# Layer norms of a four-layer transformer kernel: the centred tile computed by TensorE instead of subtracted by VectorE

## The chip, the cores and the metric

The kernel runs on one core of one Trainium2 chip. Its time is the device time of one execution in microseconds. Three runs of the kernel before gave 1905.07, 1906.73 and 1909.92 us; the median is 1906.73 us.

## The reference

Sixteen sequences of 128 tokens with 256 channels pass through four layers, one after the other: an RWKV block (32 heads of 8), a perceiver-style cross attention (16 heads of 16, RMS norm), a decoder block (self attention, cross attention, MLP) and a second RWKV block. All is in float32. The part that matters here is the layer norm:

```
def _ln(x, w, b, eps=1e-05):          # RWKV blocks, twice in each; the decoder's three are the same
    m = x.mean(-1, keepdims=True)
    v = ((x - m) ** 2).mean(-1, keepdims=True)
    return (x - m) / jnp.sqrt(v + eps) * w + b
```

Over 16 sequences that is 16 x 2 norms in the first RWKV layer, 16 x 3 in the decoder and 16 x 2 in the second RWKV layer: 112 norms with a mean. The perceiver's 16 RMS norms have no mean and are not touched. The group norm inside RWKV (over heads of 8) has code of its own and is not touched either.

## The kernel before

Channels lie on partitions and tokens on the free axis: a tile of one sequence is [128 partitions, 2 channel tiles, 128 tokens], 256 elements in a partition. A loop over a layer (`Fori`, rounds 1 to 3, round 0 written out before it) works on four sequences at once, called streams 0 to 3, each with buffers of its own (`xin`, `X`, `xc`, `sq`, `sd`, `rs`, `arena`). There are four such loops, one to a layer, and four rounds in each. Activations go to memory between layers (`between`).

Each engine has its own program with its instructions in a fixed order. `in_turns` mixes the steps of the four streams by the digits in `TURNS`; every `yield` in a stream's program ends a step, and the same step of a stream comes at the same turn on each engine. An engine takes its instructions strictly in order, so an instruction that waits holds back all behind it on that engine, other streams' too. The waits are on semaphores: `filled` counts PSUM tiles that TensorE (PE) has finished, `act_took` and `dve_took` count tiles that ScalarE (ACT) and VectorE (DVE) have read; `full(...)` and `done(...)` give the counts. `BankRing` hands out the eight PSUM banks in the order of the tiles; `tiles_of` says for each tile how many banks it takes and which engine ("A" or "V") frees it. `fill` on PE waits until the former holders of a bank are freed.

A layer norm is three tiles, so three steps, over four engines:

1. PE, `norm` at line 728: two matmuls with the constant `mean` (every element 1/256) as the stationary operand and the two channel tiles of x streaming: each output row is the mean of each token, [128, 128] (tile `mean{i}`). DVE, `norm` at line 1288, subtracts it from both channel tiles into `xc` (the subtraction is line 1291). ACT, `norm` at line 1064, squares `xc` into `sq`.
2. PE: two matmuls with `sq` as the stationary operand and a single column streaming give the variance, one value per token (tile `var{i}`). ACT adds eps into `sd`; POOL (GpSimd, line 1624) raises it to -0.5 into `rs`.
3. PE, line 723: a transpose of `rs`, broadcast over all rows (tile `scale{i}`). DVE multiplies `xc` by it (line 1297); ACT applies weight and bias.

All matmuls go through the helper `mm`, so its line 702 stands for most of PE's work in the profile, and all ACT work is at line 1062. One float32 matmul shows as two MATMUL records, each with a weight load (PEld) of its own: the 80 norms that read `X` with two matmuls each make 320 records, the 32 that read `xin` 128. In RWKV, DVE's other work is the recurrence (lines 1350 and 1361), the state product (1367), the group norm (1373, 1377, 1381, 1385) and residuals (1393, 1406); in the decoder the masked scores (1524, 1526), the row maximum and its subtraction (1515, 1517), and a small mask term (1501). POOL adds the masks (1685, 1688).

Of the kernel before, what the change touches and what calls it, by code (L numbers as in the profile page):

```python
# [22 lines left out]
ALU = mybir.AluOpType  # L23
# [30 lines left out]
def _columns(fields):  # L54
# [6 lines left out]


CONST, CONST_W = _columns([
    ("mean", P), ("ident", P), ("down", 2 * RH), ("all", 2 * P), ("head_mean", P), ("by_head", RH), ("up", 2 * P),
    ("maskcol", 1), ("eps5", 1), ("eps6", 1), ("even", 1), ("odd", 1), ("mhalf", RH)])
LIN = NC_ * C
RWKV, RWKV_W = _columns(
# [17 lines left out]
def _constants():  # L85

    p = np.arange(P)[:, None]
    m = np.arange(P)[None, :]
    s = np.arange(RH)[None, :]
    part = {  # L90
        "mean": np.full((P, P), 1.0 / C),
        "down": np.concatenate([s == P // S8 * c + p // S8 for c in range(2)], 1),
        "all": np.concatenate([m % RH == P // S8 * c + p // S8 for c in range(2)], 1),
        "up": np.concatenate([p % RH == P // S8 * c + m // S8 for c in range(2)], 1),
        "head_mean": (p % RH == m % RH) / S8, "by_head": (p % RH == s) / S8,
        "ident": p == m,
        "maskcol": np.where(p % SLOT == HD, MASKED, 0.0),
        "eps5": np.full((P, 1), 1e-5), "eps6": np.full((P, 1), 1e-6),
        "mhalf": np.full((P, RH), -0.5),
        "even": (p // HD % 2 == 0) / 4.0, "odd": (p // HD % 2 == 1) / 4.0,  # L100
    }
    return np.concatenate([np.asarray(part[k], np.float32) for k in CONST], 1)
# [66 lines left out]
def tiles_of(loop, add):  # L169


    def norm(i, mean=True):
        if mean:
            add(f"mean{i}", 1, "V")
            yield
        add(f"var{i}", 1, "A")
        yield
        add(f"scale{i}", 1, "V")
        yield

    def rwkv():
        yield from norm(0)
        add("mix", 1, "A")
        yield
        for f in range(5):
            add(f"maa.{f}", 1, "V")
            if f % 2:
                yield
        yield
        add("k", 1, "A")  # L190
        add("td1", 1, "A")
        yield
        add("v", 1, "A")
        add("td2", 1, "A")
        yield
        add("r", 1, "A")
        add("g", 1, "V")
        yield
        add("bonus", 1, "V")
        for c in range(2):  # L200
            for j in range(4):
                add(f"vb.{c}.{j}", 1, "V")
                if j % 2:
                    yield
        add("y", 1, "V")
        yield
        add("gmean", 1, "V")
        yield
        add("gvar", 1, "A")
        yield  # L210
        add("gscale", 1, "V")
        yield
        add("wo", 1, "V")
        yield
        yield from norm(1)
        add("fk", 1, "A")
        add("fr", 1, "A")
        yield
        add("fv", 1, "V")
        yield  # L220

    def softmax(a):
        add(f"byq{a}", 1, "V")
        yield
        add(f"ctx{a}", 1, "A")
        yield
        add(f"o{a}", 1, "V")
        yield

    def mlp():  # L230
        for n in range(HID // P // 4):
            add(f"hid.{n}", 1, "A")
        yield
        add("down", 1, "V")
        yield

    def perceiver():
        for h in range(2):
            add(f"pq{h}", 1, "A")
        yield  # L240
        for t in range(TQ):
            add(f"pk{t}", 1, "A")
        yield
        for b in range(GB):
            add(f"pv{b}", 1, "V")
        yield
        for b in range(GB):
            for u in range(2):
                add(f"ps{b}.{u}", 4, "V")
                yield  # L250
            add(f"pm{b}", 1, "V")
            yield
            for u, engine in enumerate("AV"):
                add(f"pt{b}.{u}", 4, "A")
                yield
                add(f"pc{b}.{u}", 1, engine)
            yield
        yield from softmax(0)
        yield from norm(0, mean=False)
        yield from mlp()  # L260

    def decoder():
        for a in range(2):
            yield from norm(a)
            add(f"dq{a}", 1, "A")
            add(f"dk{a}", 1, "A")
            add(f"dv{a}", 1, "V")
            yield
            for b in range(GB):
                add(f"ds{a}.{b}", 4, "V")  # L270
                yield
                yield
                for u in range(2):
                    add(f"dt{a}.{u}", 2, "A")
                    yield
                add(f"dc{a}.{b}", 1, "A")
                yield
            yield from softmax(a)
        yield from norm(2)
        yield from mlp()  # L280

    return {RWKV0: rwkv, RWKV1: rwkv, PERCEIVER: perceiver, DECODER: decoder}[loop]()
# [62 lines left out]
def build_program(nc, x_in, ctx_in, state_in_, pmask_in, cross_in, ltor_in, const_in, rwkv0_in, perc_in, dec_in,  # L345
                  rwkv1_in, between, out):
    ring = BankRing()
    with ExitStack() as ctx:
# [322 lines left out]
        def _(pe):  # L671
# [10 lines left out]
            def fill(h, q, name, banks=1, inputs=()):  # L682


                fixed = isinstance(h.it, int)
                counts = {}
                for tile in inputs:
                    latest(Place(h.loop, h.it).at(h.it, h.ahead), tile, q.s, counts)


                for it in ([h.it] if fixed else [2, 1]):
                    for loop, then, s, tile in ring.former[h.loop, it + h.ahead, q.s, name]:
                        now = Place(loop, then) if fixed or loop != h.loop else Place(loop, h.it).at(h.it, then - it)

                        if s != q.s or (loop, then) == (h.loop, it + h.ahead):
                            latest(now, tile, s, counts)
                for (took, _), (_, count, now) in counts.items():
                    pe.wait_ge(*took(now, count - 1))
                return tile_of(h, q, name, banks)
# [28 lines left out]
            def norm(h, q, i, n, mean=True, inputs=(), src=None):  # L728

                if mean:  # L730
                    o = fill(h, q, f"mean{i}", inputs=inputs)
                    for c in range(NC_):
                        m = mm(o[:, 0:N], const("mean"), (q.X if src is None else src)[:, c], start=(c == 0), stop=(c == 1))
                    m.then_inc(q.filled.sem, 1)
                    yield
                o = fill(h, q, f"var{i}")
                pe.wait_ge(*q.squared(h, n))
                by_token(o[:, 0:1], q.sq, const("mean")[:, 0:1]).then_inc(q.filled.sem, 1)
                yield
                o = fill(h, q, f"scale{i}")  # L740
                pe.wait_ge(*q.inverted(h, i))
                all_rows(o[:, 0:N], q.rs[:, 0:1], 1).then_inc(q.filled.sem, 1)
                yield
# [316 lines left out]
        def _(act):  # L1060
# [2 lines left out]

            def norm(h, q, i, weight, bias, dst, mean=True):
                if mean:
                    act.wait_ge(*done(h, q, f"mean{i}"))
                f(q.sq[:, :, :], q.xc[:, :, :], ACT.Square).then_inc(q.squared.sem, 1)
                if mean:
                    yield
                act.wait_ge(*full(h, q, f"var{i}"))  # L1070
                f(q.sd[:, 0:1], tile_of(h, q, f"var{i}")[:, 0:1], ACT.Identity,
                  bias=const("eps5" if mean else "eps6", w=1)).then_inc(q.act_took.sem, 1)
                yield
                if bias is not None:
                    act.wait_ge(*done(h, q, f"scale{i}"))
                    for c in range(NC_):
                        m = f(dst(c), dst(c), ACT.Identity, bias=bias(c), scale=weight(c))
                    m.then_inc(q.normed.sem, 1)
                yield
# [205 lines left out]
        def _(dve):  # L1285
            V = nc.vector

            def norm(h, q, i, dst, mean=True, src=None):
                if mean:
                    dve.wait_ge(*full(h, q, f"mean{i}"))  # L1290
                    V.tensor_tensor(q.xc[:, :, :], (q.X if src is None else src)[:, :, :],  # L1291
                                    wide(tile_of(h, q, f"mean{i}")[:, 0:N], NC_),
                                    ALU.subtract).then_inc(q.dve_took.sem, 1)
                    yield
                yield
                dve.wait_ge(*full(h, q, f"scale{i}"))
                V.tensor_tensor(dst, q.xc[:, :, :], wide(tile_of(h, q, f"scale{i}")[:, 0:N], NC_),  # L1297
                                ALU.mult).then_inc(q.dve_took.sem, 1)

# [544 lines left out]
```

## Time and profile before

| | before |
|---|---|
| median of three runs | 1906.73 us |
| the profiled execution, its own time | 1910.12 us |
| its span, first to last instruction | 1908.3 us |
| granted TensorE clock, mean | 0.936 |
| PE busy, matmul records | 1662.8 us (87%), 16416 |
| DVE busy | 1107.3 us (58%) |
| ACT busy | 851.6 us (45%) |
| POOL busy | 517.9 us (27%) |

Busy shares are means over four loops that differ. A record's duration on PE includes the time through the array, so neighbours overlap; the pace of a dense run of matmuls is read from the starts of two groups and the number of records between them. The first RWKV loop fills about 25 to 440 us of the span, the perceiver 440 to 870, the decoder 870 to 1400 and the second RWKV loop 1400 to 1908, with the streams of neighbouring layers overlapping at the joints.

### The profile page before, as it was taken

The page shows a single profiled execution, that of the slowest core. Times are in us where ns is not written, and L with a number is a line of the kernel's source. Part 1 is how long each engine was busy: PE and PEld are TensorE (multiplying, and loading weights), DVE is VectorE, ACT ScalarE, POOL GpSimd, SP SyncE. Part 2 cuts the span into 40 slices and gives each one's busy share as a digit, 9 for nine tenths or more (in the row PEclk, how much of TensorE's full clock was granted, in tenths as well). Part 3 has the DMA queues.
Part 4 walks back from the last instruction along what each step waited for, and adds up shares of the span by engine and source line. Part 5 has one row for each costly group of instructions (what it writes and reads, how often), then busy time and mean ns, then how long its engine had stood idle before and what let it go on. Part 6 is the DMA issues. An engine that isn't in the chain of part 4 may idle for free.

```text
span 1908.3 us, 44551 instructions
## 1 busy us (share of the span) xinstructions
PE 1662.8 (87%) x16416; PEld 1465.2 (77%) x16416; DVE 1107.3 (58%) x2214; ACT 851.6 (45%) x2059; POOL 517.9 (27%) x484
## 2 busy tenths in 40 slices
PE   4999898989899998998889879889888879898988
PEld 3787787868788887887778778778777667686877
DVE  2957666584534243444765755755754656758385
ACT  2344333434354554554455445455554333343433
POOL 1525242430000000002432522522522314334151
PEclk9899898989999999998999989989999789898999
DMA  4000000000300000000200000000000000000000
GB/s 162 1 22 4 20 7 8 19 15 21 121 14 28 14 28 14 10 25 9 79 9 29 4 12 27 4 12 23 1 9 7 4 13 10 8 18 7 18 2 12
DMA packets 33317, 40.64 MB, mean 21 GB/s; under 512 B 7776, under 2 KB 32480, under 8 KB 32608
## 3 DMA queue, kind: packets, MB, share of 16 engines
q1 hardware_dynamic: 33120, 37.76, 6.0%
q8 instruction: 154, 2.52, 0.6%
q14 instruction: 43, 0.35, 0.1%
HBM read 29.36 MB, written 8.39 MB: 20 GB/s over the span
## 4 chain that ended last, share of the span: by engine, by line
PE 64%; DVE 13%; issue 12%; ACT 5%; POOL 4%; DMA 1%; DVEq 1%; SPq 0%; POOLq 0%; ACTq 0%
PE ps L702 60%; ACT arena L1062 3%; PE ps L1023 3%; DVE arena L1350 2%; POOL arena L1634 2%; DVE arena L1361 1%; POOL arena L1688 1%; DVE arena L1517 1%; DVE mx L1515 1%; DVE arena L1465 1%; ACT sq L1062 1%; DVE arena L1329 1%; PE ps L887 1%; DVE X L1427 1%; PE ps L723 1%
## 5 line engine op out<-in xcount | busy, mean ns | idle before, releaser
L702 PE MATMUL ps<-arena,wa 128*128 128x128 f32 (+3 forms) x3968 | 521.7, 292 | 22.1 <-ACT arena L1062 9.3
L702 PEld LDWEIGHTS ps<-arena,wa 128*128 128x128 f32 (+3 forms) x3968 | 476.6, 198 | 51.1 <-issue 15.1
L702 PE MATMUL ps<-arena,wb 128*128 128x128 f32 (+3 forms) x3584 | 473.2, 291 | 20.9 <-POOL arena L1649 6.2
L702 PEld LDWEIGHTS ps<-arena,wb 128*128 128x128 f32 (+3 forms) x3584 | 427.4, 197 | 51.2 <-issue 22.9
L1062 ACT ACTIVATE arena<-ps 128x256 f32<-128x256 f32 (+5 forms) x480 | 260.7, 558 | 402.8 <-PE ps L702 294.9
L1624 POOL TENSOR_TENSOR rs<-sd,cst 128x1 f32<-128x1 f32 x128 | 83.8, 655 | 1004.8 <-ACT sd L1062 1004.8
L1361 DVE TENSOR_TENSOR_SCAN arena<-arena 128x256 f32<-128x256 f32 x256 | 192.1, 750 | 8.8
L702 PE MATMUL ps<-arena 128*32 128x128 f32 (+2 forms) x3584 | 144.9, 300 | 17.2 <-issue 6.2
L702 PEld LDWEIGHTS ps<-arena 128*32 128x32 f32 (+1 forms) x3584 | 110.1, 145 | 42.5 <-issue 29.9
L1634 POOL TENSOR_TENSOR arena<-arena 128x256 f32<-128x256 f32 x160 | 131.1, 838 | 37.3 <-DVE arena L1329 34.4
L1062 ACT ACT_TABLE_LOAD x106 | 136.0, 1283 | 8.6 <-issue 3.6
L702 PEld LDWEIGHTS ps<-cst,sq 128*128 128x128 f32 x640 | 88.6, 200 | 52.2 <-issue 31.6
L702 PE MATMUL ps<-cst,sq 128*128 128x1 f32 (+1 forms) x640 | 93.2, 254 | 33.3 <-ACT sq L1062 18.9
L1062 ACT ACTIVATE arena<-ps,wb 128x128 f32<-128x128 f32 x224 | 68.8, 371 | 106.3 <-DVE arena L1456 62.2
L1062 ACT ACTIVATE sq<-xc 128x256 f32<-128x256 f32 x128 | 52.8, 412 | 134.1 <-DVE xc L1291 117.6
L1350 DVE TENSOR_TENSOR arena<-arena,ps 128x254 f32<-128x254 f32 x256 | 102.7, 401 | 15.4 <-PE ps L702 13.8
L1653 POOL TENSOR_TENSOR arena<-arena 128x1024 f32<-128x1024 f32 x32 | 75.6, 2364 | 127.0 <-DVE arena L1361 127.0
L1297 DVE TENSOR_TENSOR arena<-xc,ps 128x256 f32<-128x256 f32 x112 | 46.7, 417 | 100.1 <-PE ps L723 100.0
L1023 PE MATMUL ps<-cst,arena 128*128 128x128 f32 x512 | 79.4, 307 | 24.0 <-DVE arena L1517 14.7
L1062 ACT ACTIVATE arena<-arena,wa 128x128 f32<-128x128 f32 x160 | 70.1, 486 | 58.6 <-DVE arena L1297 58.5
L1517 DVE TENSOR_TENSOR arena<-arena,mx 128x1024 f32<-128x1024 f32 x64 | 90.0, 1407 | 2.2
L1023 PEld LDWEIGHTS ps<-cst,arena 128*128 128x128 f32 x512 | 66.2, 159 | 30.0 <-issue 22.9
(106 smaller groups left out, 2156.2 us busy)
## 6 DMA issues: line engine op xcount, KB each, us to landing
between<-X SPq DMA_DIRECT2D x48, 128.0 KB, 1.7
xin<-between SPq DMA_DIRECT2D x48, 128.0 KB, 2.0
wa<-in_dec SPq DMA_DIRECT2D x1, 4369.0 KB, 14.5
cin<-in_ctx SPq DMA_DIRECT2D x32, 128.0 KB, 2.7
wb<-in_perc SPq DMA_DIRECT2D x1, 3723.0 KB, 18.9
wa<-in_rwkv SPq DMA_DIRECT2D x1, 2672.0 KB, 9.6
wb<-in_rwkv SPq DMA_DIRECT2D x1, 2672.0 KB, 9.6
xin<-in_x SPq DMA_DIRECT2D x16, 128.0 KB, 2.0
```

The source lines that it names most:

```text
L702: return pe.matmul(o, lhsT, rhs, start=start, stop=stop, skip_group_check=True)
L723: return pe.transpose(o, per_token.to_broadcast([P, P]), const("ident"))
L887: m = pe.transpose(o[:, t], ca[:, t], const("ident"))
L1023: m = pe.transpose(o[:, n // 4, (n % 4) * T:(n % 4 + 1) * T], q.tt[:, NH // 2 * u + n, :], const("ident"))
L1062: return nc.scalar.activation(o, i, fn, **kw)
L1297: V.tensor_tensor(dst, q.xc[:, :, :], wide(tile_of(h, q, f"scale{i}")[:, 0:N], NC_), ALU.mult).then_inc(q.dve_took.sem, 1)
L1350: V.tensor_tensor(q.kv[c][:, 2 * j:2 * j + 2].rearrange("p j (b t) -> p j b t", b=GB)[:, :, :, 1:T], by_row(q.kk[h.loop][:, c])[:, :, 0:T ...
L1361: m = V.tensor_tensor_scan(both, q.ws[:, c].rearrange("p g t -> p (g t)"), both, 0.0, ALU.mult, ALU.add)
L1517: V.tensor_tensor(half(q.tt, u), half(q.tt, u), inner(half(q.mx, u), T), ALU.subtract).then_inc(q.s_sub.sem, 1)
L1624: G.tensor_tensor(q.rs[:, 0:1], q.sd[:, 0:1], const("mhalf", w=1), ALU.pow).then_inc(q.inverted.sem, 1)
L1634: G.tensor_tensor(rows(q.xf[n]), rows(q.tmp[n % 2]), q.xap[:, :, 1:T + 1], ALU.add).then_inc(q.xf_ready.sem, 1)
L1653: G.tensor_tensor(q.kv[0], q.kv[0], wide(q.rr[:, 0], S8), ALU.mult).then_inc(q.r_state[0].sem, 1)
```

## The change

The constants get two more 128x128 blocks: `centre` (identity minus 1/256) and `minus` (-1/256). The tile `mean{i}` now holds the centred x for both channel tiles, [128, 2, 128], in its one PSUM bank, from four matmuls instead of two. ACT waits for that tile itself, squares it out of PSUM into `sq`, then copies it into `xc`; the copy frees the bank. DVE's subtraction is gone; DVE's multiplication waits for the `scale` tile as before and now also for ACT's copy. Line numbers move by 3 to 5.

```
--- before.py
+++ after.py
@@ -61,7 +61,7 @@
 
 
 CONST, CONST_W = _columns([
-    ("mean", P), ("ident", P), ("down", 2 * RH), ("all", 2 * P), ("head_mean", P), ("by_head", RH), ("up", 2 * P),
+    ("mean", P), ("centre", P), ("minus", P), ("ident", P), ("down", 2 * RH), ("all", 2 * P), ("head_mean", P), ("by_head", RH), ("up", 2 * P),
     ("maskcol", 1), ("eps5", 1), ("eps6", 1), ("even", 1), ("odd", 1), ("mhalf", RH)])
 LIN = NC_ * C
 RWKV, RWKV_W = _columns(
@@ -88,7 +88,7 @@
     m = np.arange(P)[None, :]
     s = np.arange(RH)[None, :]
     part = {
-        "mean": np.full((P, P), 1.0 / C),
+        "mean": np.full((P, P), 1.0 / C), "centre": (p == m) - 1.0 / C, "minus": np.full((P, P), -1.0 / C),
         "down": np.concatenate([s == P // S8 * c + p // S8 for c in range(2)], 1),
         "all": np.concatenate([m % RH == P // S8 * c + p // S8 for c in range(2)], 1),
         "up": np.concatenate([p % RH == P // S8 * c + m // S8 for c in range(2)], 1),
@@ -171,7 +171,7 @@
 
     def norm(i, mean=True):
         if mean:
-            add(f"mean{i}", 1, "V")
+            add(f"mean{i}", 1, "A")
             yield
         add(f"var{i}", 1, "A")
         yield
@@ -728,9 +728,12 @@
             def norm(h, q, i, n, mean=True, inputs=(), src=None):
 
                 if mean:
-                    o = fill(h, q, f"mean{i}", inputs=inputs)
-                    for c in range(NC_):
-                        m = mm(o[:, 0:N], const("mean"), (q.X if src is None else src)[:, c], start=(c == 0), stop=(c == 1))
+                    fill(h, q, f"mean{i}", inputs=inputs)
+                    o = pair(h, q, f"mean{i}")
+                    for d in range(NC_):
+                        for c in range(NC_):
+                            m = mm(o[:, d], const("centre" if c == d else "minus"), (q.X if src is None else src)[:, c],
+                                   start=(c == 0), stop=(c == 1))
                     m.then_inc(q.filled.sem, 1)
                     yield
                 o = fill(h, q, f"var{i}")
@@ -1063,10 +1066,12 @@
 
             def norm(h, q, i, weight, bias, dst, mean=True):
                 if mean:
-                    act.wait_ge(*done(h, q, f"mean{i}"))
-                f(q.sq[:, :, :], q.xc[:, :, :], ACT.Square).then_inc(q.squared.sem, 1)
-                if mean:
-                    yield
+                    act.wait_ge(*full(h, q, f"mean{i}"))
+                    f(q.sq[:, :, :], pair(h, q, f"mean{i}"), ACT.Square).then_inc(q.squared.sem, 1)
+                    f(q.xc[:, :, :], pair(h, q, f"mean{i}"), ACT.Copy).then_inc(q.act_took.sem, 1)
+                    yield
+                else:
+                    f(q.sq[:, :, :], q.xc[:, :, :], ACT.Square).then_inc(q.squared.sem, 1)
                 act.wait_ge(*full(h, q, f"var{i}"))
                 f(q.sd[:, 0:1], tile_of(h, q, f"var{i}")[:, 0:1], ACT.Identity,
                   bias=const("eps5" if mean else "eps6", w=1)).then_inc(q.act_took.sem, 1)
@@ -1287,13 +1292,11 @@
 
             def norm(h, q, i, dst, mean=True, src=None):
                 if mean:
-                    dve.wait_ge(*full(h, q, f"mean{i}"))
-                    V.tensor_tensor(q.xc[:, :, :], (q.X if src is None else src)[:, :, :],
-                                    wide(tile_of(h, q, f"mean{i}")[:, 0:N], NC_),
-                                    ALU.subtract).then_inc(q.dve_took.sem, 1)
                     yield
                 yield
                 dve.wait_ge(*full(h, q, f"scale{i}"))
+                if mean:
+                    dve.wait_ge(*done(h, q, f"mean{i}"))
                 V.tensor_tensor(dst, q.xc[:, :, :], wide(tile_of(h, q, f"scale{i}")[:, 0:N], NC_),
                                 ALU.mult).then_inc(q.dve_took.sem, 1)
```

The order in which PE's programs stand does not change, but every group of mean matmuls is longer. This is PE's row in the steady part of the first RWKV loop, from one stream's second norm (`X,cst`) through recurrence output (`arena,cst 32x256`), a variance (`cst,sq 128x1`), the next stream's norm, a group mean (`arena,cst 128x128`) to a `scale` tile (L723), before:

```order
L702 MATMUL ps<-X,cst 128x128 x2
L702 MATMUL ps<-arena,wa 128x128 x8
L702 MATMUL ps<-arena,cst 32x256 x8
L702 MATMUL ps<-cst,sq 128x1 x2
L702 MATMUL ps<-X,cst 128x128 x2
L702 MATMUL ps<-arena,cst 128x128 x2
L723 MATMUL ps<-cst,rs 128x128
```

The same place on PE after the change:

```order
L702 MATMUL ps<-X,cst 128x128 x4
L702 MATMUL ps<-arena,wa 128x128 x8
L702 MATMUL ps<-arena,cst 32x256 x8
L702 MATMUL ps<-cst,sq 128x1 x2
L702 MATMUL ps<-X,cst 128x128 x4
L702 MATMUL ps<-arena,cst 128x128 x2
L723 MATMUL ps<-cst,rs 128x128
```

Two float32 matmuls become four in both norms; nothing else moves.

ACT's row at that place, before (`arena<-st` places a state column, `sq<-arena` is the square of the group norm):

```order
L1062 ACTIVATE arena<-st 128x2
L1062 ACTIVATE sq<-xc 128x256
L1062 ACTIVATE sd<-ps,cst 128x1
L1062 ACTIVATE arena<-st 128x2
L1062 ACTIVATE sq<-xc 128x256
L1062 ACTIVATE sq<-arena 128x256
L1062 ACTIVATE arena<-arena,wa 128x128 x2
```

and after:

```order
L1065 ACTIVATE arena<-st 128x2
L1065 ACTIVATE sq<-ps 128x256
L1065 ACTIVATE xc<-ps 128x256
L1065 ACTIVATE sd<-ps,cst 128x1
L1065 ACTIVATE arena<-st 128x2
L1065 ACTIVATE sq<-ps 128x256
L1065 ACTIVATE xc<-ps 128x256
L1065 ACTIVATE sq<-arena 128x256
L1065 ACTIVATE arena<-arena,wa 128x128 x2
```

The copy `xc<-ps` stands directly behind each square, ahead of whatever other streams ask of ACT next; the number of ACT_TABLE_LOAD in the whole row is 54 before and after.

DVE's row in the steady part of the decoder loop, from a residual (L1427) through another stream's row maximum and subtraction to the norm, before:

```order
L1427 SCALAR_TENSOR_TENSOR X<-ps,wa,X 128x128 x2
L1420 REGISTER_ALU
L1515 TENSOR_REDUCE mx<-arena 128x8
L1517 TENSOR_TENSOR arena<-arena,mx 128x1024
L1501 TENSOR_SCALAR arena<-mc 128x128
L1290 REGISTER_ALU
L1291 TENSOR_TENSOR xc<-X,ps 128x256
L1515 TENSOR_REDUCE mx<-arena 128x8
L1517 TENSOR_TENSOR arena<-arena,mx 128x1024
```

and after:

```order
L1430 SCALAR_TENSOR_TENSOR X<-ps,wa,X 128x128 x2
L1423 REGISTER_ALU
L1518 TENSOR_REDUCE mx<-arena 128x8
L1520 TENSOR_TENSOR arena<-arena,mx 128x1024
L1504 TENSOR_SCALAR arena<-mc 128x128
L1518 TENSOR_REDUCE mx<-arena 128x8
L1520 TENSOR_TENSOR arena<-arena,mx 128x1024
```

The subtraction and its wait are gone from between two streams' softmax work.

## Rows read from the trace of the kernel before

**Rows 1.** Page, part 1: busy time, share and count of each engine.
```profile
PE 1662.8 (87%) x16416; PEld 1465.2 (77%) x16416; DVE 1107.3 (58%) x2214; ACT 851.6 (45%) x2059; POOL 517.9 (27%) x484
```
**Rows 2.** Page, part 4: the chain that ended last, share by engine.
```profile
PE 64%; DVE 13%; issue 12%; ACT 5%; POOL 4%; DMA 1%; DVEq 1%; SPq 0%; POOLq 0%; ACTq 0%
```
**Rows 3.** Loops by stretch: us, PE PEld DVE ACT POOL busy, clock, DMA, GB/s.
```profile
25.00:440.00 415.00, 371.39 (x3081) 319.42 (x3082) 283.55 (x648) 165.64 (x460) 155.70 (x173) 0.91 0.04 12
450.00:820.00 370.00, 346.82 (x4225) 310.58 (x4227) 153.06 (x290) 174.40 (x347) 7.71 (x14) 0.98 0.10 33
870.00:1400.00 530.00, 448.61 (x4825) 404.59 (x4824) 329.90 (x494) 275.37 (x636) 192.99 (x108) 0.95 0.06 19
1470.00:1885.00 415.00, 360.07 (x2951) 306.56 (x2951) 273.93 (x617) 160.91 (x436) 145.03 (x161) 0.90 0.04 10
```
**Rows 4.** PE over time, 1882 to 1892: start, us, tile, count.
```profile
1882.67 5.60 PE L702 MATMUL ps<-arena,wb 128*128 128x128 f32 x48
1888.20 0.43 PE L702 MATMUL ps<-cst,rs 128*32 128x128 f32 x8
1888.56 0.71 PE L702 MATMUL ps<-X,cst 128*128 128x128 f32 x4
1889.11 2.84 PE L702 MATMUL ps<-arena,wb 128*128 128x128 f32 x24
```
**Rows 5.** The same view, 306 to 317, where the clock is low.
```profile
306.18 0.66 PE L702 MATMUL ps<-cst,rs 128*32 128x128 f32 x8 [2.85 <-DVE rs L1381]
...
307.50 1.22 PE L702 MATMUL ps<-X,cst 128*128 128x128 f32 x4
308.51 3.62 PE L702 MATMUL ps<-arena,wa 128*128 128x128 f32 x16
```
**Rows 6.** Stretch 306.2 to 315, columns as in rows 3.
```profile
306.20:315.00 8.80, 8.80 (x60) 6.97 (x60) 5.43 (x11) 0.97 (x4) 2.58 (x2) 0.62 0.13 32
```
**Rows 7.** VectorE's subtraction, line 1291: count and ns min/median/max.
```profile
L1291 DVE TENSOR_TENSOR xc<-X,ps x80: 394/420/423, 102.5 to 1893.2; 128x256 f32<-128x256 f32 x80
L1291 DVE TENSOR_TENSOR xc<-xin,ps x32: 414/421/423, 21.3 to 1813.2; 128x256 f32<-128x256 f32 x32
```
**Rows 8.** ScalarE's groups by shape: count, busy us, mean ns, idle before.
```profile
L1062 ACT ACTIVATE arena<-ps 128x256 f32<-128x256 f32 x256 | 96.4, 382 | 219.4 <-PE ps L702 188.7 <-PE ps L893 30.5
...
L1062 ACT ACTIVATE sq<-xc 128x256 f32<-128x256 f32 x128 | 52.8, 412 | 134.1 <-DVE xc L1291 117.6 <-DVE xc L1427 16.0
```
**Rows 9.** Over time, all engines: a norm that nothing hides, 1892.3 to 1895.2.
```profile
1892.47 0.71 PE L702 MATMUL ps<-X,cst 128*128 128x128 f32 x4 [0.18 <-DVE X L1393]
...
1893.22 0.42 DVE L1291 TENSOR_TENSOR xc<-X,ps 128x256 f32<-128x256 f32 x1 [0.80 <-PE ps L702]
...
1893.67 0.42 ACT L1062 ACTIVATE sq<-xc 128x256 f32<-128x256 f32 x1 [0.99 <-DVE xc L1291]
...
1894.23 0.58 PE L702 MATMUL ps<-cst,sq 128*128 128x1 f32 x4 [0.58 <-ACT sq L1062]
```
**Rows 10.** The chain of waits, 306 to 328: start, us, what.
```profile
306.18 8.89 PE ps L702 x60
...
315.19 0.43 DVE arena L1377
...
315.64 0.42 ACT sq L1062
...
316.95 5.20 PE ps L702 x52
```
**Rows 11.** The chain of waits in the decoder, 1235 to 1240.
```profile
1237.30 0.22 DVE arena L1501
1237.51 0.34 DVE xc L1291
```
**Rows 12.** Who PE waited for: us in total, times, longest.
```profile
PE ps L702 <- ACT sq L1062: 22.7, 37, 2.2
...
PE ps L723 <- POOL rs L1624: 20.8, 11, 4.2
```
**Rows 13.** DMA issues: KB each, us from issue to landing.
```profile
wa<-in_rwkv SPq DMA_DIRECT2D x1, 2672.0 KB, 9.6
```

More of the change, by code:

```diff
@@ L63 @@
 CONST, CONST_W = _columns([
-    ("mean", P), ("ident", P), ("down", 2 * RH), ("all", 2 * P), ("head_mean", P), ("by_head", RH), ("up", 2 * P),
+    ("mean", P), ("centre", P), ("minus", P), ("ident", P), ("down", 2 * RH), ("all", 2 * P), ("head_mean", P), ("by_head", RH), ("up", 2 * P),
     ("maskcol", 1), ("eps5", 1), ("eps6", 1), ("even", 1), ("odd", 1), ("mhalf", RH)])
@@ L90, in _constants @@
     part = {
-        "mean": np.full((P, P), 1.0 / C),
+        "mean": np.full((P, P), 1.0 / C), "centre": (p == m) - 1.0 / C, "minus": np.full((P, P), -1.0 / C),
         "down": np.concatenate([s == P // S8 * c + p // S8 for c in range(2)], 1),
@@ L173, in norm @@
         if mean:
-            add(f"mean{i}", 1, "V")
+            add(f"mean{i}", 1, "A")
             yield
@@ L730, in norm @@
                 if mean:
-                    o = fill(h, q, f"mean{i}", inputs=inputs)
-                    for c in range(NC_):
-                        m = mm(o[:, 0:N], const("mean"), (q.X if src is None else src)[:, c], start=(c == 0), stop=(c == 1))
+                    fill(h, q, f"mean{i}", inputs=inputs)
+                    o = pair(h, q, f"mean{i}")
+                    for d in range(NC_):
+                        for c in range(NC_):
+                            m = mm(o[:, d], const("centre" if c == d else "minus"), (q.X if src is None else src)[:, c],
+                                   start=(c == 0), stop=(c == 1))
                     m.then_inc(q.filled.sem, 1)
@@ L1065, in norm @@
                 if mean:
-                    act.wait_ge(*done(h, q, f"mean{i}"))
-                f(q.sq[:, :, :], q.xc[:, :, :], ACT.Square).then_inc(q.squared.sem, 1)
-                if mean:
+                    act.wait_ge(*full(h, q, f"mean{i}"))
+                    f(q.sq[:, :, :], pair(h, q, f"mean{i}"), ACT.Square).then_inc(q.squared.sem, 1)
+                    f(q.xc[:, :, :], pair(h, q, f"mean{i}"), ACT.Copy).then_inc(q.act_took.sem, 1)
                     yield
+                else:
+                    f(q.sq[:, :, :], q.xc[:, :, :], ACT.Square).then_inc(q.squared.sem, 1)
                 act.wait_ge(*full(h, q, f"var{i}"))
@@ L1289, in norm @@
                 if mean:
[L1290 to L1293, printed above, removed]
                     yield
@@ L1296, in norm @@
                 dve.wait_ge(*full(h, q, f"scale{i}"))
+                if mean:
+                    dve.wait_ge(*done(h, q, f"mean{i}"))
                 V.tensor_tensor(dst, q.xc[:, :, :], wide(tile_of(h, q, f"scale{i}")[:, 0:N], NC_),
```

## The prediction

> **What bounds the kernel now.** I read the page's busy line first, then the chain of waits, then the four loops as stretches, then single groups over time. The busy line has PE at 87%, DVE at 58% and ACT at 45% [rows 1]: TensorE is the fullest engine, and 1908.3 - 1662.8 = 245 us of the span are left to it. The chain says what those shares cannot, namely which work the end of the program really hangs on: 64% of it is PE, 13% DVE, 12% short unexplained gaps, 5% ACT, 4% POOL [rows 2]. The loops differ [rows 3]. The perceiver is nearly pure PE (347 of 370 us, clock 0.98) and has no norm with a mean. The RWKV loops have PE at 89% and 87%, DVE at 68% and 66%, and the lowest clock, 0.91 and 0.90; the decoder has PE at 85%, DVE at 62%, ACT at 52%, clock 0.95. So the change takes time from an engine that holds 13% of the chain and gives more than it takes to the one that holds 64%. That is the whole argument; the rest is its size.
>
> **PE: two more float32 matmuls in each of 112 norms.** Two matmuls are four MATMUL records, so 448 records. In a dense run at the full clock 48 records take 1888.20 - 1882.67 = 5.53 us, 0.115 each; the four of a norm take 1889.11 - 1888.56 = 0.55 us, 0.1375 each with the switch from the group before [rows 4]. The switch is paid once per group, so an added record costs 0.115. At the low clock the four of a norm take 308.51 - 307.50 = 1.01 us and not 0.55 [rows 5], in a stretch whose granted clock is 0.62 after PE had stood still for 2.85 us [rows 5, 6]. So a norm's four added records cost 0.46 us at 2.4 GHz and about 0.9 at 1.2 GHz. With the span's mean granted clock of 0.936 the total is 448 x 0.115 / 0.936 = 55 us of PE time. Of PE's time, how much sets the end? The chain spends 64% of the span on PE; a record on the chain lengthens it in full. 55 x 0.64 = +35 us. Lower bound: a record added just before a stall is swallowed by it, down to 0. Upper bound: all of it on the path, 55.
>
> The clearest place is the RWKV stretch from 306: the chain runs through 8.89 us of PE without a break [rows 10], and both norm groups that the order shows there lie inside it. In it DVE's subtraction and ACT's square do not appear: PE has other work until the variance is due. There the change brings +0.9 to +1.4 us and no gain.
>
> **DVE: 112 subtractions gone.** 80 x 0.420 + 32 x 0.421 = 47.1 us of DVE time [rows 7]. By DVE's share of the chain, 0.13 x 47.1 = -6.1 us. A place where it counts: in the decoder the subtraction stands behind another stream's softmax and the chain does pass through it, 0.34 us [rows 11]. Bounds: 0 (all hidden) to -47.
>
> **ACT: 112 copies added, squares read PSUM.** A 128x256 operation out of PSUM takes 0.382 us, the square out of SBUF 0.412 [rows 8]. The copies are 112 x 0.382 = 42.8 us, the squares save 112 x 0.03 = 3.4. By ACT's 5% of the chain: +2.0 us. What hides the copy is ACT's idle time, 55% of the span; it has no one waiting for it soon, as DVE needs `xc` only two tiles later: the wait that the change adds there, ahead of the multiplication, is over by then, because the copy ended before the variance was even begun, so nothing queued on DVE behind it is held. Without that cover, the next ACT instruction (the group norm's square in the RWKV order shown, or a residual stream's state copy) starts 0.38 us late. Bounds: 0 to +43. The bank of the tile is now freed by ACT's copy, and no longer held until DVE comes to it behind its other work; before the copy come only the four matmuls and the square.
>
> **A norm that nothing hides.** Near the end PE waits for its own norm: mean at 1892.47, variance at 1894.23, 1.76 us [rows 9]. After: the four extra records take the group from 0.71 to 1.17 us, one handoff (0.04) and one square (0.39) follow, then the 0.14 that PE takes to start: 1892.47 + 1.17 + 0.04 + 0.39 + 0.14 = 1894.21. The step saved and the matmuls added cancel. So the change gains only where the subtraction was late in DVE's queue, and PE stood waiting for it.
>
> **Start.** The constants grow by 256 columns, 128 partitions of 4 bytes: 128 KB in the queue ahead of the first weights, which land at 9.6 us for 2672 KB [rows 13]: 128 / 2672 x 9.6 = +0.5 us.
>
> **Clock.** With as many stalls and more matmuls between them, PE's granted clock should rise slightly. The 1.2 GHz time is 2 x (1 - 0.936) x 1908 = 244 us; half of that, 122 us, is what the clock costs. I take back one twentieth, -6 us. Bounds: +12 (a tenth more of it, if stalls fall worse) to -50 (below).
>
> **Sum.** +35 - 6.1 + 2.0 + 0.5 - 6 = +25 us on the profiled execution's 1910.1 (span 1908.3 and 1.8 around it): 1935.5. That execution lies 3.4 us above the median of the runs, so the predicted median is 1932.
>
> **A rule beside this sum.** The Trainium skill, "Trainium Kernel Development and Optimization", Best Practices, says to judge the distance from the limit by how busy weight loading is, and not by the busy share of matmuls. By that rule PE would be at 77% and not at 87% here [rows 1], and the stalls that can swallow added matmuls would be larger; it speaks for the second rival below, and the row bears it out in part, since the busy records overlap.
>
> **Rivals.**
> 1. *The clock pays (ends faster).* Place: RWKV loops and decoder. The perceiver's granted clock is 0.98, the RWKV loops' 0.91 and 0.90, the decoder's 0.95 [rows 3]. If the added matmuls shorten PE's stalls so far that these loops come up to 0.98, the clock gives back 830 x (0.98 - 0.905) + 530 x 0.03 = 78 us of PE time, 50 on the chain; the net is 35 - 6 + 2 + 0.5 - 50 = -18, a median of 1888. It decides from 32 us returned on, a mean clock near 0.955 in the RWKV loops. For it: the stretch of 0.62 stands right behind a stall [rows 5, 6]. Against: those stalls come from DVE's recurrence and reciprocal, which stay. The Trainium skill, "TensorE: Matmul & The Clock Gate", What's actually happening, has activity releasing the throttle; by that, a return of some size is to be expected.
> 2. *Swallowed.* The added matmuls sit mostly before stalls, and the subtraction's queueing goes: PE waited 22.7 us for squares and 20.8 for the inverse deviation [rows 12]. If half of both goes, -22, and the PE share on the path is 50%, +27: with the small terms the net is about +2, a median of 1909. Against: the subtraction was in time in most places, and the largest waits for squares are the group norm's.
> 3. *Heavier.* All added PE time on the path (+55), half the copies too (+21), no clock return, nothing from DVE: +76, a median of 1983. Against: PE idles 13% of the span, and some norms stand before a wait.
>
> **Chances.** The forecast case, +8 to +45, has 0.58. Rival 1 has 0.15, rival 2 0.17 (0.14 within 0.3%, 0.03 just above), rival 3 0.10. Two measurements of this kernel can be told apart from about 0.3%, 5.7 us. So faster 0.15, same 0.14, slower 0.58 + 0.03 + 0.10 = 0.71. Range: down to 1901, which takes in the swallowed case and the near part of the first rival; up to 1957, which takes in the case that all added PE time is on the path and the other terms stand (55 - 6.1 + 2.0 + 0.5 = +51).
>
> **What the profile after would show.** PE records 16416 + 448 = 16864 (less any not recorded), PE busy up by about 50 us and its share still 87 to 88%; DVE busy near 1060, ACT near 891, table loads still 106. The norm groups with `X,cst` at x8, 1.0 us from their start to the next group's. The four perceiver rounds unchanged, 370 us for the stretch of rows 3: if that moves by more than 1 us, something other than the norms is at work. Each RWKV round (105 us in this trace) longer by 2 to 3 us; the decoder's by 2 to 3 of some 140. Wrong would be: the RWKV loops shorter with a clock above 0.95 (rival 1); a round's length unchanged with PE's waits for `sq` and `rs` gone (rival 2); ACT's copies in the chain of waits (rival 3).

## The result and the profile after

The changed kernel takes 1924.39 us (median of four runs, 1919.93 to 1928.36) against 1908.02 for the kernel before (median of four): a ratio of 1.0087, interval 1.006 to 1.0113, +16.4 us. Forecast were +25 us and 1932. On a second chip with more runs the same pair gave 1932.21 against 1914.64, ratio 1.0082 (1.0048 to 1.0116), +17.6. The sign, the engine that the cost comes from and the size within the range were right; +25 was half as much again as what came.

The page of the changed kernel, busy time as in [rows 1]:

```profile
PE 1703.3 (89%) x16864; PEld 1513.8 (79%) x16864; DVE 1066.6 (56%) x2102; ACT 881.1 (46%) x2171; POOL 518.7 (27%) x484
```

PE has its 448 records more and is 40.5 us busier; DVE is 40.7 us less busy, ACT 29.5 more. The last two are less than the forecast 47.1 and 39.4, which counted each record in full: neighbours overlap on an engine, so that a subtraction of 0.41 us held VectorE for 0.33 (below). The span grew by 9.8 us in this pair of executions (the fastest of the changed kernel's four), so of PE's 40 us some 31 came out of its idle time.

Groups of the changed kernel by shape, where [rows 8] had `sq<-xc` at 412 ns (columns: count, busy us, mean ns, idle before):

```profile
L702 PE MATMUL ps<-X,cst 128*128 128x128 f32 x640 | 97.6, 299 | 17.7 <-DVE X L1307 8.3 <-DVE X L1430 7.8 <-DVE arena L1353 0.8
L702 PE MATMUL ps<-xin,cst 128*128 128x128 f32 x256 | 36.4, 288 | 22.9 <-DVE wa L1562 19.7 <-issue 3.3
...
L1065 ACT ACTIVATE sq<-ps 128x256 f32<-128x256 f32 x112 | 42.3, 378 | 72.5 <-PE ps L702 71.4
L1065 ACT ACTIVATE xc<-ps 128x256 f32<-128x256 f32 x112 | 42.2, 377 | 0.0
```

Square and copy out of PSUM take what the neighbouring rows promised. ACT's wait before the square fell from 117.6 us to 71.4; by itself that shows no gain, since it is idle time of an engine that is busy for 46% of the span.

The norm that nothing hides, at the end, over time (compare [rows 9]):

```profile
1902.19 1.16 PE L702 MATMUL ps<-X,cst 128*128 128x128 f32 x8 [0.17 <-DVE X L1396]
...
1903.38 0.38 ACT L1065 ACTIVATE sq<-ps 128x256 f32<-128x256 f32 x1 [0.98 <-PE ps L702]
...
1903.91 0.58 PE L702 MATMUL ps<-cst,sq 128*128 128x1 f32 x4 [0.46 <-ACT sq L1065]
```

From the first mean matmul to the first variance matmul: 1.72 us, before 1.76, forecast 1.74. The step through VectorE and two more matmuls cost the same.

The decoder, where a norm stands among another stream's softmax, was one of the chain's places [rows 11]. One place in both kernels, first before, then after: it starts with the norm's matmuls on `X`, goes on to the transposes of the softmax (L1023, after L1026), and ends at the `scale` tile (L723).

```profile
1205.94 0.71 PE L702 MATMUL ps<-X,cst 128*128 128x128 f32 x4 [0.70 <-DVE X L1427]
...
1208.56 0.41 DVE L1291 TENSOR_TENSOR xc<-X,ps 128x256 f32<-128x256 f32 x1
1208.89 1.21 DVE L1524 TENSOR_TENSOR arena<-ps,ltor 128x1024 f32<-128x1024 f32 x1
...
1209.02 1.09 PE L1023 MATMUL ps<-cst,arena 128*128 128x128 f32 x8 [1.26 <-DVE xc L1291]
...
1217.46 0.45 PE L723 MATMUL ps<-cst,rs 128*128 128x128 f32 x1 [4.16 <-POOL rs L1624]
```

```profile
1207.05 1.16 PE L702 MATMUL ps<-X,cst 128*128 128x128 f32 x8 [0.70 <-DVE X L1430]
...
1209.67 1.21 DVE L1527 TENSOR_TENSOR arena<-ps,ltor 128x1024 f32<-128x1024 f32 x1
...
1209.76 1.07 PE L1026 MATMUL ps<-cst,arena 128*128 128x128 f32 x8 [0.45 <-DVE arena L1520]
...
1218.23 0.45 PE L723 MATMUL ps<-cst,rs 128*128 128x128 f32 x1 [4.14 <-POOL rs L1627]
```

Before, the transposes waited 1.26 us, until the subtraction freed their bank; from the norm's start to `scale` were 11.52 us. After, they wait 0.45 us for the softmax alone, and the way to `scale` is 11.18 us. The 0.45 us of added matmuls is swallowed by the wait, and the masked product (L1524, then POOL's mask sums, then `scale`) comes earlier by just the 0.33 us that the subtraction had held VectorE between 1208.56 and 1208.89. Here the change gains.

In this stretch of RWKV there is no such wait. The stretch of [rows 5, 10] in the changed kernel:

```profile
315.13 0.61 PE L702 MATMUL ps<-cst,rs 128*32 128x128 f32 x8 [2.85 <-DVE rs L1384]
...
316.40 2.08 PE L702 MATMUL ps<-X,cst 128*128 128x128 f32 x8
318.26 2.14 PE L702 MATMUL ps<-arena,wa 128*128 128x128 f32 x16
...
321.80 1.14 PE L702 MATMUL ps<-X,cst 128*128 128x128 f32 x8
322.78 0.61 PE L702 MATMUL ps<-arena,cst 128*128 128x128 f32 x4
```

The stall before it is the same 2.85 us, and the two norm groups take 1.86 and 0.98 us to the next group's start where they took 1.01 and 0.53 (307.50 to 308.51 and 313.92 to 314.45): +1.30 us, with a granted clock of 0.50 in the first of the two and 1.00 in the second, in both traces. The forecast was +0.9 to +1.4. The 16 records behind the first take 2.07 us here, at a granted clock of 0.90, and took 3.55 before, at 0.50: a good part of what one sees between two single traces is such luck.

### The profile page after: what moved, and what is told of

The parts are those of the page before. It is cut to its first block and busy times, and to the rows that moved or that the text cites. A ratio compares the mean times of both kernels' runs of the same rounds, so it can differ in the third digit from the quotient of the medians.

```text
span 1918.1 us, 45467 instructions
## 1 busy us (share of the span) xinstructions
PE 1703.3 (89%) x16864; PEld 1513.8 (79%) x16864; DVE 1066.6 (56%) x2102; ACT 881.1 (46%) x2171; POOL 518.7 (27%) x484
## 5 line engine op out<-in xcount | busy, mean ns | idle before, releaser
L702 PE MATMUL ps<-arena,wa 128*128 128x128 f32 (+3 forms) x3968 | 515.9, 290 | 21.1 <-ACT arena L1065 11.8
L702 PEld LDWEIGHTS ps<-arena,wa 128*128 128x128 f32 (+3 forms) x3968 | 470.5, 197 | 49.8 <-ACT arena L1065 14.0
L702 PEld LDWEIGHTS ps<-arena,wb 128*128 128x128 f32 (+3 forms) x3584 | 431.4, 199 | 45.2 <-issue 18.8
L1637 POOL TENSOR_TENSOR arena<-arena 128x256 f32<-128x256 f32 x160 | 131.6, 841 | 39.1 <-DVE arena L1332 37.5
L702 PE MATMUL ps<-X,cst 128*128 128x128 f32 x640 | 97.6, 299 | 17.7 <-DVE X L1307 8.3
L1353 DVE TENSOR_TENSOR arena<-arena,ps 128x254 f32<-128x254 f32 x256 | 102.5, 400 | 15.1 <-PE ps L702 14.1
L702 PEld LDWEIGHTS ps<-X,cst 128*128 128x128 f32 x640 | 83.7, 204 | 27.7 <-issue 16.8
L1065 ACT ACTIVATE sd<-ps,cst 128x1 f32<-128x1 f32 (+1 forms) x160 | 42.6, 266 | 127.0 <-PE ps L702 125.5
```

The costliest lines, as they stand in the source:

```text
L702: return pe.matmul(o, lhsT, rhs, start=start, stop=stop, skip_group_check=True)
L1065: return nc.scalar.activation(o, i, fn, **kw)
L1353: V.tensor_tensor(q.kv[c][:, 2 * j:2 * j + 2].rearrange("p j (b t) -> p j b t", b=GB)[:, :, :, 1:T], by_row(q.kk[h.loop][:, c])[:, :, 0:T ...
L1637: G.tensor_tensor(rows(q.xf[n]), rows(q.tmp[n % 2]), q.xap[:, :, 1:T + 1], ALU.add).then_inc(q.xf_ready.sem, 1)
```

## The experiments

**One part alone: TensorE's price, the worth of the rest.** The first kernel is the one before with the two matmuls added; the second is the changed one with two matmuls taken off: it leaves out the term that crosses the two channel tiles, so it computes another norm, and only its time is of use.

```
 # e1_pe_only, in TensorE's norm of the kernel before, after the two matmuls
+                    for c in range(NC_):
+                        m = mm(o[:, N:2 * N], const("mean"), (...)[:, c], start=(c == 0), stop=(c == 1))
 # e2_half_pe, in TensorE's norm of the changed kernel
-                        for c in range(NC_):
-                            m = mm(o[:, d], const("centre" if c == d else "minus"), (...)[:, c], ...)
+                        m = mm(o[:, d], const("centre"), (...)[:, d])
```

> The kernel before with two more matmuls in each of the 112 norms (the mean written a second time into the unused half of the tile's bank); VectorE still subtracts, ScalarE does what it did. Theory A (my sum: added TensorE time costs by its share of the chain, +35, the clock gives back 6, the subtraction is worth 6 and the copy costs 2): before +29 us, so about 13 us slower than the changed kernel. Theory B (swallowed: stalls take up more than half of the added matmuls and the subtraction was worth nothing): before +16 us, the same as the changed kernel within 4. Theory C (the subtraction in VectorE's queue was worth much more than 6): before +40 or more.

> The changed kernel with two matmuls in each norm instead of four: each channel tile is multiplied by the block 'centre' alone, the cross term with 'minus' is left out. TensorE's count of matmuls is that of the kernel before; subtraction gone, square and copy out of PSUM as in the change. It shows what the change is worth without its price on TensorE. Theory A: before -4 us (subtraction -6, copy +2), so 0.998. Theory B: before +0 to +2. Theory C: before -15 or more. The clock's theory (clock returns more than 20 us with added matmuls): the granted clock here stays at the 0.936 of before while the changed kernel has 0.94.

Measured: TensorE's part alone 1937.57 us, ratio 1.0128 (1.0101 to 1.0155), +24.3. Everything but TensorE's part 1911.83, ratio 0.9992 (0.9973 to 1.0012), -1.4: not to be told from nothing. Theory C falls. Theory A's +29 and -4 are each a little too large, B's +16 too small: the added 51.5 us of TensorE time (448 x 0.115) cost 47% of itself on the kernel before. By medians the parts don't add: 24.3 - 1.4 is 22.9, and the change came to 16 to 18. But each ratio is uncertain by 0.002 to 0.0035, that is 4 to 7 us, so it is not shown that they fail to add. The clock had its part, and against the expectation: the twelve runs without TensorE's added part had a mean granted clock of 0.930 and not the 0.936 expected, where the kernel before had 0.934 and the kernel with TensorE's part alone 0.936.

**One layer kind alone.** `tiles_of`, and the three `norm` functions, take the new way where the loop is in a tuple and the old way elsewhere.

```
+CENTRED = (DECODER,)          # e3; (RWKV0, RWKV1) in e4
-            add(f"mean{i}", 1, "A")
+            add(f"mean{i}", 1, "A" if loop in CENTRED else "V")
```

> The change in the decoder's three norms alone (48 of 112); the RWKV loops keep the subtraction. In the profile of the changed kernel the decoder's rounds took 138.8, 140.0, 139.2 us against 136.3, 143.4, 139.2 before, although 12 norms a round added 5.5 us of TensorE time. Theory A (a share of the chain everywhere): +25 x 48/112 = before +9 us at the most, +7 by the measured total. Theory D (the decoder's stalls behind VectorE's and GpSimd's softmax work swallow it all, and VectorE's relief pays the rest): before -2 to +2 us.

> The change in the two RWKV layers alone (64 of 112 norms); the decoder keeps the subtraction. In the changed kernel's profile a steady RWKV round took 3.6 and 4.2 us more (8 norms x 0.46 = 3.7 us of TensorE). Theory A: +16 x 64/112 = before +9 us. Theory D: the whole of the loss is here, 8 rounds x 2 to 4 us = before +16 us or more, the decoder's part being nothing.

Measured: decoder alone 1922.16 us, ratio 1.0033 (1.0009 to 1.0058); RWKV alone 1916.21, ratio 1.0016 (0.9995 to 1.0037). By the totals theory D does badly twice: it wanted nothing for the decoder and +16 for RWKV. Theory A's +7 to +9 fits the decoder's ratio, and its +9 is too much for RWKV's. The single runs scatter: the decoder variant's twelve lay between 1909.71 and 1931.45, and 29 runs of the kernel before, on that chip, between 1907.02 and 1923.15. They go with their granted clock: pooled over all kernels, each about its own mean, 0.01 of clock goes with 13 us (correlation -0.79). But the decoder variant's mean clock was 0.934, that of the kernel before too, so the clock does not explain its longer total. The traces tell more by stretches, one trace to each variant. In the decoder variant's trace three steady decoder rounds took 419.3 us (four traces of the kernel before have a mean of 422.8), while its perceiver, which no kernel here changes, took 426.9, at this clock:

```profile
486.40:913.30 426.90, 398.38 (x4768) 357.76 (x4764) 172.70 (x332) 207.06 (x410) 19.17 (x22) 0.96 0.09 29
913.30:1332.60 419.30, 369.19 (x3977) 337.54 (x3978) 245.05 (x351) 230.75 (x546) 147.29 (x84) 0.96 0.07 21
```

So that trace's excess is not in the decoder at all. Besides the perceiver, it lies in the second RWKV layer, which this variant leaves as it was too: two steady rounds took 223.3 us, and 215.0 to 217.2 in four traces of the kernel before. Totals and stretches do not agree here, and these two variants leave it open where the decoder's change costs its 6 us.

**The same kernels again, the copy doubled, the matmuls doubled.** The copy is made first into a buffer that no one reads; the mean is written three times instead of once.

```
 # e6_two_copies, in ScalarE's norm of the changed kernel
+                    f(q.junk[:, :, :], pair(h, q, f"mean{i}"), ACT.Copy)
 # e7_pe_twice, as e1 but
+                    for d in (1, 2):
+                        for c in range(NC_):
+                            m = mm(o[:, d * N:(d + 1) * N], const("mean"), (...)[:, c], ...)
```

> The changed kernel once more, unaltered, beside the two variants below on one chip. The single runs so far scatter with the granted clock: over all kernels pooled, 0.01 of clock goes with 13 us. Theory A with the clock apart: at equal clock the change costs +19 us, and its clock lies 0.005 above that of the kernel before, which gives 6 to 9 us back: the ratio is 1.006 to 1.009. If the clock gives nothing back, the clock is that of before within 0.002 and the ratio 1.010.

> The changed kernel with ScalarE's copy made twice, the first time into a buffer that no one reads: 112 x 0.38 = 43 us more for ScalarE, nothing else changed. Theory A (ScalarE holds 5% of the chain): changed kernel +2 us, not to be told from it. Theory E (the copy stands in front of what TensorE waits for next and costs by itself about 1 us in an RWKV round and more): changed kernel +8 to +16 us.

> The kernel before with four more matmuls a norm instead of two (the mean written three times, into 384 columns of the same bank): twice the added TensorE time of the first experiment, which came to +24 us for 448 records. If added TensorE time costs by a fixed share of it that lies on the path: +49 us. If stalls swallow the first part and then are used up, more: +60 to +75. If the clock goes on giving back: +40 to +45.

Measured: the changed kernel 1.0082, as told above, mean clock of its runs 0.938 where the kernel before had 0.932, as theory A had it; so the clock does give something back. Two copies 1936.83, ratio 1.0124 (1.0089 to 1.0159): 4.6 us above the changed kernel by medians, with intervals that overlap; the means differ by 5.7 us, give or take 6.3. The copy costs between nothing and about 12 us, and the experiment can't tell theory A's +2 from the +8 of theory E. Four more matmuls a norm 1982.66, ratio 1.0348 (1.0314 to 1.0382), +68: the first 448 records cost 24 us, the second 448 cost 44, that is 47% and then 85% of their TensorE time. The expectation's second line, swallowed first and then used up, is the one that holds.

**Further traces of both kernels.**

> The kernel before once more, for a second trace. The perceiver's steady rounds took 107.0 and 105.9 us in the first trace of before (10 us of them at 1.2 GHz) and 103.9 and 102.4 in that of the changed kernel (3 us), although no norm of it is changed. If that is the clock's phase and not the change, this trace may show either, and each us at 1.2 GHz goes with 0.4 to 0.5 us of a round.

> The kernel before, a third trace, to tell by stretches what the change does from what the granted clock does by itself. Two theories on the perceiver, which the change leaves alone but which took 420.4 and 419.1 us in two traces of before and 413.3 and 418.6 in two of the changed kernel (fourth to eighth store). F (the clock's phase, drawn anew in each execution): further traces of either kernel fall anywhere in 413 to 427, and the length goes with the granted clock. G (the change itself shifts the perceiver, since its streams enter it at other times): before stays at 419 to 421.

> The changed kernel, a third trace. Under F its perceiver stretch falls anywhere in 413 to 427; under G it stays at 413 to 419, below the kernel before. The steady RWKV rounds (second and third, together) 220 to 223 us against 212 to 215 before, by either theory; three decoder rounds 418 to 421 against 418 to 423.

> The kernel before, a fourth trace; as for the third: F says 413 to 427 us for the perceiver stretch, G says 419 to 421.

> The changed kernel, a fourth trace; F says 413 to 427 us for the perceiver stretch, G says 413 to 419. If both kernels' perceiver means over four traces differ by over 3 us, G has something; if by less, F stands.

The five single executions gave 1910.38, 1914.76 and 1914.24 us for the kernel before, 1925.49 and 1930.31 for the changed one. With them each kernel has four traces. Cut where the fourth stream of a round stores its result, and averaged; the time at 1.2 GHz is added up from each trace's clock record:

| stretch | before, us | after, us | difference | at 1.2 GHz before / after | matmuls alone (e1) | doubled (e7) |
|---|---|---|---|---|---|---|
| to the first round's end | 149.3 | 153.5 | +4.2 | 17.9 / 17.9 | 153.8 | 155.3 |
| RWKV, two steady rounds | 215.6 | 221.5 | +5.9 | 35.0 / 35.8 | 220.2 | 230.7 |
| joint to the perceiver | 123.0 | 121.6 | -1.4 | 18.8 / 17.7 | 124.0 | 126.4 |
| perceiver, four rounds | 419.3 | 414.8 | -4.5 | 24.7 / 19.8 | 416.3 | 426.9 |
| decoder, three rounds | 422.8 | 419.7 | -3.1 | 50.3 / 34.1 | 422.9 | 434.5 |
| decoder's end and second RWKV's start | 267.7 | 271.5 | +3.8 | 52.9 / 50.3 | 276.3 | 278.5 |
| second RWKV, two steady rounds | 216.5 | 224.3 | +7.8 | 34.1 / 39.3 | 223.8 | 232.7 |
| the rest | 96.4 | 98.8 | +2.4 | 14.5 / 17.3 | 98.6 | 99.5 |
| span | 1910.6 | 1925.7 | +15.1 | 248 / 232 | 1935.9 | 1984.6 |

The perceiver took 420.4, 419.1, 422.1, 415.5 us before and 413.3, 418.6, 413.7, 413.6 after; over all fourteen traces, variants included, its length follows its time at 1.2 GHz, from 413 us at 17 to 427 at 38. The means differ by 4.5 us and the low-clock times by 4.9, which at half speed is 2.5 us of TensorE work. By the mark set beforehand (over 3 us) theory G has something, but one trace of before lies at 415.5, among the changed kernel's, so the draw of the clock (F) is in it too. The two extremes of the kernel before:

```profile
488.70:910.80 422.10, 393.54 (x4754) 353.13 (x4750) 173.82 (x335) 205.94 (x407) 19.20 (x22) 0.96 0.09 30
```

```profile
491.40:906.90 415.50, 388.46 (x4754) 348.14 (x4750) 173.84 (x335) 205.92 (x407) 19.23 (x22) 0.98 0.09 30
```

The same program, the same records, 6.6 us apart with the clock at 0.96 and 0.98. In the expectations two ranges set for the kernel before were missed as well: its RWKV rounds took 215.7 and 218.9 us in the third and fourth traces (forecast 212 to 215) and its decoder 424.8 and 424.4 (418 to 423). In the decoder the difference is larger than the scatter: time at 1.2 GHz was 44 to 55 us in the four traces of before, 31 to 41 in those of after. A trace of each, the kernel before first:

```profile
903.10:1326.00 422.90, 360.33 (x3834) 326.37 (x3836) 258.01 (x387) 221.45 (x510) 147.60 (x84) 0.94 0.07 21
```

```profile
909.70:1327.60 417.90, 365.62 (x3976) 334.14 (x3975) 245.32 (x351) 231.10 (x546) 147.40 (x84) 0.96 0.07 21
```

Five us more of PE busy, 13 us less of VectorE, and a shorter stretch at a higher clock. The variants with more TensorE work in the decoder had 37.5 (e1), 37.5 (e3), 30.7 (e6) and 41.0 us (e7) at 1.2 GHz, the one without (e2) 54.6: the added work goes with a higher clock there. With the matmuls alone (e1) the decoder took 422.9 us and the kernel before 422.8, so that the added 16.6 us of matmuls cost nothing there even with the subtraction in place, with 13 us less at 1.2 GHz; that is a single trace. Another speaks against a clean rule: the RWKV variant (e4), whose decoder is that of before, had 41.0 us and the shortest stretch of all, 412.5. So the lower clock time in the decoder is measured, and that the added work is its only cause is not. The Trainium skill's rule that activity releases the throttle ("TensorE: Matmul & The Clock Gate", What's actually happening) agrees with the traces of both kernels in the decoder, and not with those in RWKV, where the low time stayed at 35 us in the first layer and rose from 34 to 39 in the second.

## Why the prediction was right, and where it was off

- **PE's chain share sets the price: right in kind.** TensorE's part alone was forecast at +35 (+29 with the clock) and came to +24. The order of the two figures is as argued: the engine that holds 64% of the chain got work, the one that holds 13% lost some.
- **The share is not one number.** This is the term that was mis-sized. 64% was laid over all 112 norms, and over the whole kernel it was 47%. By the table the four steady RWKV rounds grew by 13.7 us; 2.0 of that is at the turns of the loop (below), which leaves 2.9 us a round for 8 norms x 0.46 = 3.7: near 80%. In the first RWKV layer the variants bear this out: with the change in the loop (e4) or the matmuls alone (e1) the two rounds took 223.5 and 220.2 us, without added matmuls (e2, e3) 215.8 and 214.6. In the second layer they do so less well, for the decoder variant had 223.3 us there with no norm of it changed, and 5 us more at 1.2 GHz in the changed kernel are 2.6 us of its growth. The decoder's three rounds, with 36 norms and 16.6 us of added matmuls, got 3.1 us shorter. The forecast had +2 to +3 a round there. Both effects that I had put among the rivals show in the decoder: waits swallow the matmuls (the place at 1209), and there are 16 us less at 1.2 GHz. How the saving divides between them is not settled, nor why the decoder's change alone made the total 6 us longer.
- **VectorE -6.1 us: small, as forecast.** With the copy that replaces it, and without added matmuls, the removal is worth 1.4 us, within noise; beside them the medians say 7, with some 8 us of uncertainty. Whether it is worth more beside added matmuls is not shown.
- **ACT +2 us: not resolved.** 0 to 12 by the doubled copy. The forecast had the copy ended before the variance was begun. At the norm's end above it was not: the copy ran from 1903.67 to 1904.05, the variance began at 1903.91. Once in the changed kernel's trace TensorE's wait is even put down to the copy: at 1438.81 the variance's matmuls begin after 0.75 us idle, 0.33 us after the square that they read had ended and right behind the copy. The chain of the changed kernel breaks off after about a quarter of its span in the profile, so that view could not be used on it.
- **The clock's -6: about right in sum.** 16 us less at 1.2 GHz over the span; at half speed that is 8 us of TensorE work. The twentieth that was taken back had no reason beyond a guess, so that it came out is in part luck. The sum named no place for it. It lies in the decoder and the perceiver, where rival 1 had most of such a return in the RWKV loops.
- **The perceiver unchanged within 1 us: wrong.** It moved by 4.5 us in the mean. The test was badly chosen: one kernel's own traces differ by 6.6 us there.
- **A lone norm neutral: right**, 1.72 us for 1.74.
- **The range.** Its upper end by its own terms is 1906.7 + 51.4 = 1958 and not 1957; nothing hangs on it.
- **Rivals.** Rival 1 (the clock pays for all) falls: the RWKV loops' clock stayed at 0.92. Rival 2 (swallowed) holds in the decoder by its stretches, not in RWKV, where the stretches put the cost. Rival 3 falls on the change, and what it describes is what the second pair of matmuls met.

One cost was not foreseen: PE's wait at the turn of an RWKV loop, where the program branches back for the next round. Sixteen such waits in the four traces of before lie between 2.42 and 2.96 us; of sixteen in the changed kernel's, ten lie between 2.43 and 3.01 and six between 4.04 and 4.34, which makes 2.0 us over the four turns of a trace. The changed kernel's trace at such a turn, where before stood 2.42:

```profile
332.36 0.42 ACT L1065 ACTIVATE sq<-arena 128x256 f32<-128x256 f32 x1 [2.33 <-DVE arena L1380]
...
336.98 1.06 PE L702 MATMUL ps<-cst,sq 128*128 128x32 f32 x4 [4.20 <-issue]
```

The square that it needs had ended at 332.78; for the 4.2 us until 336.98 no other engine is waited for. What stands in this time is a transfer of instructions. The DMA view has one packet on the queue `q8 instruction` in the wait of the kernel before (323.4 to 327.0) and two in that of the changed one (332.4 to 337.0). So it is in all 56 turns of RWKV loops in the fourteen traces. In each of the 48 short ones, with a wait of 2.36 to 3.02 us, exactly one 16 KB packet of instructions is under way, which takes 0.9 to 1.5 us; in each of the 8 long ones, of 4.04 to 4.34 us, there are two that overlap, and the longer of them takes 1.9 to 2.3 us. The branch itself is in the traces too. After each of the 112 branches back (all four loops) such a packet starts within 0.6 to 1.6 us, and TensorE's next matmul comes 3.5 to 5.3 us after the branch; after the 56 branches that leave their loop it comes within 0.2 us. The Trainium skill, "Runtime: NRT & Kernel Launch", Instruction fetch mechanics, says that a taken branch can force a fetch before execution goes on; these traces agree with that. They do not say for which engine a packet is. The variants had the long form in 2 of 24 turns (once each in e3 and e4). Why two packets overlap more often in the changed program stays open. No version that beats the kernel before came out of this: with the matmuls for free the change would be worth 1.4 us, which is within noise.

## What to carry to other kernels

Moving a step off a half-idle engine onto the one that holds the chain cost here most of what the added work takes where that engine had no wait, and nothing where a wait stood next to it: take the price stretch by stretch, not by the mean share. A removed step is worth little by itself when its consumer's turn comes later anyway; look at the place where someone waits for it. And before a change of 1% is judged by a stretch, take a second trace of the same kernel, and set the stretches beside the totals: here they did not agree on the decoder.

## What the runs showed of the hardware

- One and the same program scatters together with its granted clock: 1907 to 1923 us in 29 runs, 0.01 of clock going with 13 us; the unaltered perceiver took 413 to 427 us with 17 to 38 us at 1.2 GHz.
- A float32 matmul of 128 columns is two records at a pace of 0.112 to 0.115 us each at 2.4 GHz; a pair of matmuls added to a group, with its weight loads, cost 0.45 us at the full clock and 0.85 at the low one.
- A stretch of the decoder with 16.6 us more matmuls, partly in front of waits, ended 3.1 us earlier in the mean of four traces, with 16 us less at 1.2 GHz.
- The turn of a loop cost PE 2.4 to 3.0 us with one 16 KB transfer of instructions under way, and 4.0 to 4.3 us with two that overlapped (56 turns of RWKV loops, no exception). After the 56 branches that left a loop the next matmul came within 0.2 us.
